# ScalarE begins the final stores of a decoder layer in place of SyncE

**Profile.** The page is one execution under the profiler, slowest core; times in us unless marked ns, Lnnn a source line. Parts: engine busy times, 40 slices in busy tenths (PEclk is TensorE's granted clock), DMA queues, the critical chain, the costliest instruction groups (busy, mean ns, idle before and its releaser), DMA issues.

```text
span 1442.6 us, 27326 instructions
## 1 busy us (share of the span) xinstructions
PE 1299.1 (90%) x8200; PEld 925.1 (64%) x8200; DVE 994.0 (69%) x3227; ACT 729.1 (51%) x1923; POOL 592.2 (41%) x846
## 2 busy tenths in 40 slices
PE   5798999899899899899999989986799999999990
PEld 4455676576576576576567656563588888888870
DVE  5698678767767767867867876768655555555554
ACT  2466656656646656656665664746322222222224
POOL 0235425425424524633542542412444544454434
PEclk9699999999999999999999999997899999999995
DMA  8000000000001001000000000066467767767757
GB/s 251 16 8 9 30 31 16 31 31 15 30 13 33 31 1 45 2 29 30 16 30 31 16 2 31 1 219 191 99 147 151 148 150 148 148 150 150 148 116 240
DMA packets 75756, 107.67 MB, mean 75 GB/s; under 512 B 12801, under 2 KB 40961, under 8 KB 75489
## 3 DMA queue, kind: packets, MB, share of 16 engines
q1 hardware_dynamic: 61984, 87.25, 21.5%
q0 software_dynamic: 13632, 18.69, 7.7%
HBM read 83.87 MB, written 22.05 MB: 73 GB/s over the span
## 4 chain that ended last, share of the span: by engine, by line
PE 66%; DVE 15%; ACT 9%; issue 6%; DMA 2%; POOL 0%; SPq 0%; DVEq 0%; ACTq 0%; POOLq 0%
PE PS L773 13%; PE PS L676 10%; PE PS L795 9%; PE PS L660 7%; PE PS L587 6%; ACT arena L867 5%; PE PS L650 4%; DVE arena L1122 4%; PE PS L513 3%; ACT w2H L843 2%; PE PS L576 2%; PE PS L787 2%; PE PS L539 2%; DVE w1H L1131 1%; PE PS L505 1%
## 5 line engine op out<-in xcount | busy, mean ns | idle before, releaser
L1541 POOL TENSOR_SCALAR arena<-arena 128x512 f32<-128x512 f32 (+3 forms) x512 | 276.8, 545 | 422.3 <-DVE arena L1127 419.3
L867 ACT ACTIVATE arena<-arena 128x512 f32<-128x512 f32 (+3 forms) x512 | 285.6, 559 | 172.9 <-DVE arena L1122 169.0
L1122 DVE CUSTOM_DVE_ANT_0 arena<-PS,cst 128x512 f32<-128x512 f32 (+3 forms) x512 | 243.9, 477 | 10.4 <-PE PS L650 10.1
L660 PE MATMUL PS<-cst,arena 128*128 128x128 f32 x1280 | 227.1, 290 | 19.2 <-ACT arena L891 9.0
L660 PEld LDWEIGHTS PS<-cst,arena 128*128 128x128 f32 x1280 | 143.3, 144 | 101.8 <-issue 48.3
L650 PE MATMUL PS<-w2H 64*128 64x512 f32 (+3 forms) x1536 | 191.4, 355 | 15.6 <-DVE arena L1122 13.5
L1573 POOL DMA_INDIRECT sum_rows<-arena,scatter_l x71 | 112.5, 1585 | 182.9 <-DVE arena L1446 168.5
L991 ACT ACTIVATE hT<-PS 128x512 f32<-128x512 f32 x71 | 42.5, 599 | 275.7 <-PE PS L787 275.7
L650 PEld LDWEIGHTS PS<-w2H 64*128 64x128 f32 x1536 | 116.9, 189 | 82.1 <-DVE arena L1122 52.4
L676 PE MATMUL PS<-arena 128*64 128x512 f32 (+3 forms) x1024 | 157.0, 448 | 10.1 <-DVE w2H L1033 7.6
L891 ACT ACTIVATE arena<-PS 128x512 f32<-128x512 f32 (+3 forms) x256 | 110.2, 431 | 109.7 <-PE PS L660 109.6
(11 more groups left out here) (174 smaller groups left out, 2240.4 us busy)
## 6 DMA issues: line engine op xcount, KB each, us to landing
arena<-in_b SPq DMA_DIRECT2D x142, 256.0 KB, 4.4
arena<-in_xT SPq DMA_DIRECT2D x8, 512.0 KB, 4.0
arena<-in_cT SPq DMA_DIRECT2D x8, 512.0 KB, 5.0
arena<-in_x SPq DMA_DIRECT2D x8, 512.0 KB, 3.9
x_rows<-arena SPq DMA_DIRECT2D x8, 512.0 KB, 3.6
sum_rows<-arena SPq DMA_DIRECT2D x8, 512.0 KB, 4.7
arena<-in_W1T SPq DMA_DIRECT2D x1, 4096.0 KB, 24.6
arena<-in_W3T SPq DMA_DIRECT2D x1, 4096.0 KB, 16.5
```

The costliest lines, as they stand in the source:

```text
L660: last = nc.tensor.transpose(PS[:, 4 + e, j * P:(j + 1) * P], prob[:, u % BUFS, j * P:(j + 1) * P], ident)
L867: A(prob[:, b, 0:n], prob[:, b, 0:n], ACT.Exp, bias=smin[:, b:b + 1], scale=-1.0, accum_out=ssum[:, b:b + 1]).then_inc(a_e, 1)
L1122: V.tensor_tensor_reduce(prob[:, b, 0:n], PS[:, score_bank(r, u), 0:n], cst[:, C_MASK + SEQ - n:C_MASK + SEQ], 1.0, 3.0 * FAR, ALU.add, AL ...
L1541: G.tensor_scalar(prob[:, b, 0:n], prob[:, b, 0:n], sinv[:, b:b + 1], 1.0, ALU.mult, ALU.mult).then_inc(g_n, 1)
```

**Starting point.**

| what | value |
|---|---|
| time, median of 3 runs | 1446.34 us |
| profiled execution: its time, its span | 1444.4 us, 1442.6 us |
| TensorE, VectorE, ScalarE, GpSimd busy over the span | 90%, 69%, 51%, 41% |
| last stage: first load begun, last store begun | 1413.92 us, 1440.1 us |
| ScalarE's first instruction in the last stage | 1420.14 us |

**Reference program.**

```python
x = _layernorm(x + _L0_attn_ref(x, ...), axis=-1)
x = _layernorm(x + _L0_xattn_ref(x, ctx_1024, ctx_1024, ...), axis=-1)
x = _layernorm(x + _L0_ffn_ref(x, ...), axis=-1)      # 4096 rows of 256 float32
```

**Change tried.** The store of each group is begun by ScalarE, on its own queue, behind its two instructions and a wait for their completion. SyncE keeps the loads; for the first 8 groups it waits for the same count before it loads again into the buffer just read.

```diff
             for i in range(GROUPS):
-                sp.wait_ge(c_o, GT * (i + 1))
-                sp.dma_start(out[i * GT * P:(i + 1) * GT * P, :].rearrange("(p a) d -> p a d", p=P), oo[:, i % STORES])\
-                  .then_inc(s_out[i % STORES], 16)
                 if i + DEPTH < GROUPS:
+                    sp.wait_ge(c_o, GT * (i + 1))
                     load_mix(i + DEPTH)
...
                 for t in range(GT):
                     A(oo[:, i % STORES, t, :], xx[:, i % DEPTH, t, :], ACT.Identity, bias=shift4[:, i % DEPTH, t:t + 1],
                       scale=rstd4[:, i % DEPTH, t:t + 1]).then_inc(c_o, 1)
+                act.wait_ge(c_o, GT * (i + 1))
+                act.dma_start(out[i * GT * P:(i + 1) * GT * P, :].rearrange("(p a) d -> p a d", p=P), oo[:, i % STORES])\
+                   .then_inc(s_out[i % STORES], 16)
```

**Outcome.** The kernel needs nearly the same time, 0.41% more.

The changed kernel took 1451.23 us, the median of seven runs (1447.61 to 1453.5), against 1446.34 us of the kernel before, also of seven. The ratio is 1.0041, with a 95% interval of 1.0021 to 1.0061: slower by 0.2 to 0.6 per cent, or about 6 us (3 to 9); the two medians differ by 4.9 us.

A forecast was written before the change was run, and what follows sets the result against it. ScalarE's work, its buffer waits and the last store's landing were taken to set the end. The last store beginning about 3 us later, with small bubbles, added 3.5 us to the kernel before: 1449.8 us, range 1444 to 1456.

The forecast's parts named there:

- The mechanism: Last stage: beginning 16 stores moves from beside ScalarE's work to between its groups, making the end about 3 us later.
- The cost of a group: ScalarE, last stage: 1.05 work, 0.07 wait and 0.34 beginning, about 1.46 us; 16 groups 23.4 us instead of 20.0.
- bubbles: Small gaps in the last stage, which raised the forecast addition from about 3 us to 3.5 us.
- The waits for output buffers: ScalarE, last stage: 3.1 us of waits should vanish, four groups lasting 5.8 us against a longest landing of 5.3 us.
- The end: End of the span: the last store begins about 3 us later and lands as before.
- The forecast's way to a larger loss: Each issue on ScalarE costs 0.78 us, a group 1.9 us, end about 10 us later; slower by over 0.5%: chance 0.18.
- The other way: Stores on their own queue avoid waiting behind loads; time could stay, at most 3.1 us won; faster by over 0.5%: 0.04.
- What SyncE gained: SyncE, last stage: saves 0.34 us before each load, but ScalarE does not wait for loads.

**Why the prediction was right, and where it was short.**

The forecast was 1449.8 us, a quarter of a per cent slower, and the time was 1451.23 us, slower by 0.41% (0.21 to 0.61). The middle of that interval lies within half a per cent, as forecast, though its upper end does not. The mechanism held; two small terms were mis-sized, and one reason was told too broadly.

**The main cause.** In the last stage of the changed kernel ScalarE sets the pace, and behind each group it waits for its own two results, which empties it, and then begins the store with nothing left to compute. That costs a gap of 0.44 to 0.50 us a group, 0.34 to 0.38 of it the beginning itself. ScalarE's stretch from first to last instruction grew from 19.96 to 24.57 us, and the last stage from 28.68 to 33.29 us. Both parts are needed. In three kernels that leave the stores to SyncE, the wait alone gave 20.72 us; a small DMA begun after each group with no wait gave 19.68; the wait and the small DMA together gave 24.65, with a time 0.33% (0.18 to 0.48) over the kernel before. And with ScalarE beginning the real stores, but each one a group later and with 8 output buffers, the stretch was 18.87 us and the time that of the kernel before (ratio 0.9994, 0.9977 to 1.0011). One group later but with the 4 buffers as they were, in a single run, it was 21.54 us, 4.6 us of them in waits for buffers.

**The cost of a group.** The forecast was 1.05 us of work, 0.07 for the wait and 0.34 for the beginning, 1.46 us; the trace has 1.56. ScalarE's stretch grew by 4.6 us, where 3.0 and half a microsecond for bubbles, 3.5 us, were forecast until the last store begins. (The forecast's sum of 23.4 us holds the last store's beginning, and the 20.0 us of the kernel before that it was set against do not; counted alike the sum gives 3.0.) Over the 15 gaps, 7.1 us in all, the waits took 0.5 us where 0.07 a group would be about 1, and the beginnings 5.3 where 5.1 were counted. Two terms were too small. Some 0.1 us went by after each beginning until ScalarE computed again, 1.4 us in all in place of the half microsecond. And a pair took 1.09 us instead of 1.05, since it no longer overlaps the pair before, which made the work 0.6 us longer; with the wait alone the work grew as much, from 16.85 to 17.45 us.

**The waits for output buffers.** They were to vanish, and did: 3.1 us before, none after. With 1.56 us a group, four groups last 6.3 us, and the longest landing was 4.5 us. That is already in the sum, as it was in the forecast: the gaps grew from 3.1 to 7.1 us, and the work from 16.85 to 17.46.

**The end.** The last store was to land as before. From its beginning to the end of the span it was 2.5 us before and after.

**The rivals.** The forecast's way to a larger loss, beginnings of 0.78 us on ScalarE, did not come; the longest took 0.376 us. That a crowded queue made SyncE's longest beginnings long was assumed and not tried. The other way, in which stores on their own queue make up for it, was not seen: the median landing went from 3.2 to 3.4 us, the longest from 5.3 to 4.5. The bytes on a second queue are not needed to explain the loss: the small DMA, which with 8 KB a group lengthened ScalarE's stretch to 24.65 us, cost as much as the stores.

**What was told too broadly.** The forecast took the beginning of a store as time of ScalarE because it stands between two groups. It is so only behind the wait. With a small DMA begun after each group and no wait ahead of it, ScalarE's first five pairs followed each other every 1.04 us, without idle time. Less the waits for output buffers its stretch was 16.9 us there (19.68 - 2.8), as in the kernel before (19.96 - 3.1). The Trainium skill's page "Perfetto Trace Analysis", section "Sequencer Loop", says that a sequencer pushes an engine's instructions into a queue, and executes control instructions itself. The traces agree: that of the kernel that begins each store one group later with 4 buffers shows a store being begun from 1424.30 to 1424.68 us while ScalarE computes from 1424.22 to 1424.82.

**What SyncE gained.** It was relieved of 16 beginnings of 0.34 us each in the median, which lay beside ScalarE's work. Once ScalarE had begun, it waited only for output buffers, 3.1 us. There they did lie on the path: the chain that ended last in the kernel before passes through two stores, from the beginning on SyncE to the landing:

```profile
1425.40 5.31 DMA out_rows<-arena
...
1431.91 4.06 DMA out_rows<-arena
```

The Trainium skill's page "DMA: Bandwidth & Descriptors", section "Issuing engines are not separate DMA queues", says that starting DMAs from several engines saves only the sequencers' time to start them. This case agrees, and adds that the time is then spent on another sequencer: 0.35 us a group, on the engine that then sets the pace.

**What to carry to other kernels.**

Before moving the beginning of a DMA to the engine that computes its data, see in the stage's timeline whether that engine sets the pace, and whether it must wait for its own results first. Such a wait costs little alone (0.07 us a group here), but whatever the sequencer does behind it is done with an empty engine. If the engine has to begin its own stores, let it do so one group later, and give it buffers enough for that: with 4 buffers it waited 4.6 us for them, with 8 not at all. Even that form was no faster here than leaving the stores to SyncE.

**What the runs showed of the hardware.**

- Beginning a DMA on ScalarE took about the same for 8 KB (0.33 to 0.38 us) and for 256 KB (0.34 to 0.38 us in the changed kernel), both from 128 partitions. But each store in two halves of 64 partitions typically took 0.47 us for the first half and 0.62 us for the second to begin, so that the split kernel was 1.07% slower than the one before. What makes the smaller DMAs dearer was not tried.
- A DMA that needs no result of ScalarE was begun beside its running instructions at no cost that its timeline shows: 16 of them left its stretch at 19.68 us, against 19.96 without, and at 16.9 us in both kernels without the waits for output buffers.
